# Gate weights of a conditioned feed-forward block: prepared from transposed units by VectorE and GpSimd in place of TensorE's weight rounds

## The chip, the core and the metric

The kernel runs on one core of a Trainium2 chip. Its time is the device time of one launch in microseconds. It was run three times before the change, and once more under the hardware profiler.

## The reference

The input x has 16 batches of 512 tokens by 512 features. Each batch has a profile number that picks the weights of a small conditioning block (512 to 128 to 512 with a relu, a residual, a layer norm with gain and bias). Its result h goes through a feed-forward block with fake quantisation, and x is added:

```python
def act_qdq(x):                       # one scale for the whole tensor
    scale = max(max(abs(x)) / 32767, 1e-12)
    return clip(round(x / scale), -32768, 32767) * scale
def lpbq_dequant(w):                  # one scale for each block of 32 inputs, 4 bits
    wb = w.reshape(O, I // 32, 32)
    s = maximum(max(abs(wb), axis=-1, keepdims=True) / 7, 1e-12)
    return (clip(round(wb / s), -8, 7) * s).reshape(O, I)
z = relu(h0 @ Wd[profile] + bd);  y = h0 + z @ Wu[profile] + bu       # h0 is x of a batch
h = layernorm(y) * g + b
h = act_qdq(h)
up   = act_qdq(h @ lpbq_dequant(w_up).T)          # 512 -> 1536
gate = act_qdq(h @ lpbq_dequant(w_gate).T)        # 512 -> 1536
gate = act_qdq(gate * fixed_qdq_u16(sigmoid(gate)))
out  = x + act_qdq(gate * up) @ lpbq_dequant(w_down).T
```

The whole-tensor scales force stages: all of h before its scale is known, all of gate and of up before theirs.

## The kernel before

The work is written by hand, engine by engine; each engine runs its own list in order, and semaphores tie the lists together. Stages in order of time: conditioning of the 16 batches (to 229 us, where the maximum over h is spread to all partitions), the gate products (from 232.3 us to about 675), the up products, and the down products.

The gate product is done in the Strassen-Winograd way: seven products on blocks of a quarter's size in place of eight. For this each of six pieces of the gate weights (three parts of 512 outputs, two halves `kt` of a part) must be at hand as seven 128x128 matrices for each of two column groups `g`: the blocks A11, A12, A21, A22 and three or four sums of them, each split into a high half-precision part and a remainder. They lie in `wgs`, one piece after the other.

Before the change these matrices are made during the conditioning stage. The weights arrive in their own layout, outputs on partitions (`nat[0]`, also used for the block maxima, `L1063`), in three parts of 128x2048:

- VectorE multiplies a part by the reciprocals of its scales to int16 (`part_quant`, L1099, passes 4, 6, 8),
- ScalarE turns it to half precision (`part_float`, L709),
- GpSimd multiplies by the scales (`part_values`, L632, passes 5, 7, 9),
- ScalarE takes the high half (`part_upper`, L715) and GpSimd the remainder (`part_lower`, L639, one pass later),
- TensorE, in passes 8 to 13, transposes and adds in one: `part_round` multiplies each block with rows of `signs`, which hold identity matrices of either sign and zeros, 28 matmuls in all (L1697), into the four PSUM banks that the transposes of h use too,
- ScalarE (`evac_round`, L721, L722) and VectorE (`lower_round`, L1115, L1116) move the sums from PSUM into `wgs` as high and low parts, and only then may TensorE transpose h (`part_evac`).

The conditioning stage is a loop over batches b. In pass b TensorE runs `z_mm(b + 1)` (L1664, eight matmul records), the round if there is one, `y_mm(b)` (L1677 and L1679, two pairs of token tiles, three PSUM banks in turn), and `transposes(b - 1)` (L1687). VectorE runs `stats(b)`: four additions of x (L1139, the first starts as soon as y's first tile is there), four batch-norm statistics (L1143), five small instructions to the variance; then `reduce_h(b - 2)` (L1173, a maximum), `shifts(b)` (L1169, a 128x4 instruction that needs GpSimd's reciprocal root `rstd`, L665), and the weight work of the pass. ScalarE runs relu (L733), the round's copies, `evac_h` (L748), `norm` (L740). SP issues the loads of batch b + 3 once `y_mm(b)` is done: activations (L372), down weights (L379), and in the same turn the up weights and bias, x, and the small columns. In front of some of them stand waits for the weight work, since the buffers `nat[0]` and `part_16` lie in the slots of batches 11 to 15.

The scales themselves: block maxima in passes 1 and 2, the scales in pass 2, and their reciprocals and roundings in pass 3 (ended by L1091, semaphore `scales_ok`). The weights for up and down are prepared later, during the gate products, in the way that the change takes over for gate: `load_half` issues one load of transposed weights and eight loads that spread a row of scales or reciprocals over 32 partitions each (L403, L406), and `w_quant_u` multiplies twice (L1107, L1109).

## Time and profile before

| | us |
|---|---|
| median of three runs | 1647.79 |
| lowest and highest run | 1642.36, 1647.85 |
| the profiled execution | 1645.46 |
| its span, first to last instruction | 1643.7 |
| TensorE busy in the span | 1601.2 (97%) |
| VectorE busy | 1365.8 (83%) |
| ScalarE busy | 984.1 (60%) |
| GpSimd busy | 219.9 (13%) |

The first two rows are of plain runs, the others of the one execution that was recorded; every duration below is from that one. Busy shares are means over stages with different limits, so a stage is read from its own stretch. In the page's 40 slices (41 us each) TensorE is at 8 or 9 tenths in the first six and at 9 in nearly all others; VectorE is at 9, 8, 7, 7 tenths in slices two to five. PE stands for TensorE, DVE for VectorE, ACT for ScalarE, POOL for GpSimd; a "q" behind a name is the engine's queue. L1139 is line 1139 of the kernel before.

### The profile page before, as it was taken

To read this page: it belongs to the slowest core of one execution; us is meant where nothing else is said; L and a number is where in the kernel's file an instruction comes from. 1 tells how busy PE (TensorE), PEld (TensorE's weight loads), DVE (VectorE), ACT (ScalarE), POOL (GpSimd) and SP (SyncE) were. 2 spreads that over 40 slices of the span, in tenths; PEclk is the share of its full clock that TensorE was granted. 3 is DMA by queue.
4 is the path that set the end of the run, shared out by engine and by line. 5 is a ranking of instruction groups with operands and counts; after the bars stand their busy time and mean duration, and the time that the engine had idled before them with its cause. 6 is when DMAs were issued, how large, how long until landed. Compare 5 with 4: busy or idle time off the path is not lost.

```text
span 1643.7 us, 19532 instructions
## 1 busy us (share of the span) xinstructions
PE 1601.2 (97%) x7206; PEld 730.3 (44%) x7206; DVE 1365.8 (83%) x1495; ACT 984.1 (60%) x776; POOL 219.9 (13%) x153
## 2 busy tenths in 40 slices
PE   8888989999999999999999999999998999999999
PEld 3444444444444444444444444444443344444444
DVE  4987788898899988699988888888769889999972
ACT  2565566333233423498878778777587676767630
POOL 1044000000010100041211211100000221322121
PEclk9999989999999999999999999999999999999999
DMA  9662502553457666697877877777797666756611
GB/s 352 232 231 90 199 1 102 205 182 125 170 177 209 204 222 221 242 318 267 272 262 258 266 260 262 256 253 252 276 355 284 230 247 243 282 218 256 244 64 52
DMA packets 107215, 363.36 MB, mean 221 GB/s; under 512 B 11954, under 2 KB 18674, under 8 KB 87682
## 3 DMA queue, kind: packets, MB, share of 16 engines
q1 hardware_dynamic: 98418, 345.59, 60.0%
q10 hardware_dynamic: 8720, 16.78, 2.8%
q8 instruction: 44, 0.72, 0.2%
q14 instruction: 33, 0.27, 0.1%
HBM read 216.16 MB, written 146.17 MB: 220 GB/s over the span
## 4 chain that ended last, share of the span: by engine, by line
PE 78%; DVE 10%; ACT 4%; issue 3%; DMA 2%; POOL 1%; SPq 0%; DVEq 0%; ACTq 0%; POOLq 0%
PE psum L1758 10%; PE psum L1760 10%; PE psum L1759 10%; PE psum L1802 9%; PE psum L1804 9%; PE psum L1803 9%; PE psum L1873 6%; PE psum L1875 6%; PE psum L1874 6%; DVE wgs L1516 2%; PE psum L1679 2%; PE psum L1664 2%; DMA hmem<-up_scr 2%; DVE hmax L1173 1%; ACT hmem L974 1%
## 5 line engine op out<-in xcount | busy, mean ns | idle before, releaser
L1758 PE MATMUL psum<-hmem 128*128 128x512 f16 x768 | 291.1, 379 | 0.1
L1759 PE MATMUL psum<-hmem 128*128 128x512 f16 x768 | 291.1, 379 | 0.0
L1760 PE MATMUL psum<-hmem 128*128 128x512 f16 x768 | 291.1, 379 | 0.0
L1802 PE MATMUL psum<-hmem,wgs 128*128 128x512 f16 x672 | 254.7, 379 | 1.3 <-DVE hmem L1288 0.8
L1804 PE MATMUL psum<-hmem,wgs 128*128 128x512 f16 x672 | 254.7, 379 | 0.0
L1803 PE MATMUL psum<-hmem,wgs 128*128 128x512 f16 x672 | 254.7, 379 | 0.0
L1873 PE MATMUL psum<-hmem 128*128 128x512 f16 x532 | 203.5, 383 | 8.6 <-ACT hmem L989 4.4
L1874 PE MATMUL psum<-hmem 128*128 128x512 f16 x532 | 203.5, 382 | 0.0
L1875 PE MATMUL psum<-hmem 128*128 128x512 f16 x532 | 203.2, 382 | 0.0
L1227 DVE CUSTOM_DVE_ANT_0 hmem<-psum,hmem 128x512 f32<-128x512 f32 x192 | 127.6, 688 | 39.8 <-PE psum L1804 37.4
L1419 DVE TENSOR_REDUCE umax<-hmem 128x2048 f32 (+1 forms) x47 | 107.4, 2286 | 45.2 <-ACT wgs L899 40.4
L773 ACT ACTIVATE hmem<-psum 128x2048 f32<-128x2048 f32 x47 | 88.1, 1875 | 73.9 <-PE psum L1760 73.9
L940 ACT ACTIVATE wgs<-hmem,K 128x2048 int16<-128x2048 f32 x48 | 95.3, 1998 | 55.5 <-DMA hmem<-up_scr 31.2
L1758 PEld LDWEIGHTS psum<-hmem 128*128 128x128 f16 x768 | 75.1, 98 | 91.0 <-issue 0.6
L1760 PEld LDWEIGHTS psum<-hmem 128*128 128x128 f16 x768 | 75.1, 98 | 90.7
L1759 PEld LDWEIGHTS psum<-hmem 128*128 128x128 f16 x768 | 75.1, 98 | 90.5
L1249 DVE TENSOR_REDUCE gabs<-hmem 128x1 f32<-128x1024 f32 x96 | 112.6, 1215 | 3.3
L878 ACT ACTIVATE wgs<-hmem,K 128x2048 int16<-128x2048 f32 x48 | 95.6, 1992 | 15.8 <-DVE hmem L1410 8.5
L1802 PEld LDWEIGHTS psum<-hmem,wgs 128*128 128x128 f16 x672 | 65.7, 98 | 82.4 <-DVE hmem L1288 1.8
L1804 PEld LDWEIGHTS psum<-hmem,wgs 128*128 128x128 f16 x672 | 65.7, 98 | 79.3
L1803 PEld LDWEIGHTS psum<-hmem,wgs 128*128 128x128 f16 x672 | 65.7, 98 | 78.7
L1564 DVE TENSOR_TENSOR hmem<-hmem 128x2048 f16<-128x2048 f16 x61 | 85.5, 1428 | 15.4 <-PE psum L1875 15.3
(211 smaller groups left out, 2653.8 us busy)
## 6 DMA issues: line engine op xcount, KB each, us to landing
gate_scr<-hmem SPq DMA_DIRECT2D x48, 1024.0 KB, 5.0
hmem<-gate_scr SPq DMA_DIRECT2D x48, 1024.0 KB, 7.2
hmem<-up_scr SPq DMA_DIRECT2D x48, 1024.0 KB, 6.6
up_scr<-hmem SPq DMA_DIRECT2D x47, 1024.0 KB, 4.6
hmem<-xT_in SPq DMA_DIRECT2D x16, 1024.0 KB, 5.4
hmem<-x_in SPq DMA_DIRECT2D x16, 1024.0 KB, 6.2
wgs<-g_scr SPq DMA_DIRECT2D x32, 512.0 KB, 6.7
hmem<-xT_in SPq DMA_DIRECT2D x32, 512.0 KB, 4.4
```

The costliest lines, as they stand in the source:

```text
L1227: V.tensor_tensor_reduce(view[:, at * S:(at + 1) * S], bank[:, g, :], view[:, copy_at * S:(copy_at + 1) * S], 1.0, 0.0, ALU.add, ALU.max, ...
L1249: V.tensor_reduce(gabs[:, col_:col_ + 1], g_raw[n % 2][:, g, u, :], AX.X, ALU.max, apply_absolute_value=True).then_inc(g_abs, 1)
L1419: V.tensor_reduce(umax[:, bass.ds(n, 1)], raw[h], AX.X, ALU.max, apply_absolute_value=True)
L1758: T.matmul(half[m % 2][:, o, :], hi, ah, start=(kt == 0), stop=False)
L1759: T.matmul(half[m % 2][:, o, :], hi, al, start=False, stop=False)
L1760: last = T.matmul(half[m % 2][:, o, :], lo, ah, start=False, stop=(kt == HK - 1))
L1802: T.matmul(bank[:, g, :], hi, mh, start=first, stop=False, skip_group_check=chained)
L1803: T.matmul(bank[:, g, :], hi, ml, start=False, stop=False, skip_group_check=chained)
L1804: last = T.matmul(bank[:, g, :], lo, mh, start=False, stop=(kt == 1), skip_group_check=chained)
L1873: T.matmul(bank[:, g, :], hi, mh, start=first, stop=False, skip_group_check=chained)
L1874: T.matmul(bank[:, g, :], hi, ml, start=False, stop=False, skip_group_check=chained)
L1875: last = T.matmul(bank[:, g, :], lo, mh, start=False, stop=end, skip_group_check=chained)
```

## The change

The host now gives the gate weights a second time, transposed and cut into six units of 128x1024 (inputs on partitions; for each column group the blocks A12, A11, A21, A22 side by side), and the block maxima come from an array in that same order, so that a scale's row can be spread over 32 partitions. For each unit d:

- SP loads the unit and eight broadcasts (`load_gate_unit`), after having written scales and reciprocals out once (`spill_gate_scales`, pass 3). Loads stand at the end of SP's passes 3, 4, 5, 6, 7 and 9; there are two buffers, one in the slots of batches 13 to 15 and one in the still free part of `wgs`, and units 2, 3, 4 and 5 wait until an earlier unit's lower half is done.
- VectorE multiplies twice (`unit_quant`, passes 4 to 8 and 10).
- GpSimd makes the four sums (`gate_sums`).
- In the next pass ScalarE writes the high parts (`gate_upper`) and VectorE the low parts (`gate_lower`, now behind the shift).

TensorE's rounds, `signs`, ScalarE's `part_float` and `part_upper` and GpSimd's `part_values` and `part_lower` are gone. On SP the activations of batch 13 now wait for the products of the last unit, and those of batch 14 for its lower half. Two of the seven matrices have changed places or sign, which is why one combination of the activations (`combine`, n = 4) subtracts the other way round.

```diff
-        quant_at = {4 + 2 * p: p for p in range(NG)}
-        values_at = {5 + 2 * p: p for p in range(NG)}
-        lower_at = {6 + 2 * p: p for p in range(NG)}
-        round_at = {8 + r: (r // 2, r % 2) for r in range(2 * NG)}
+        quant_at = {4: 0, 5: 1, 6: 2, 7: 3, 8: 4, 10: 5}
+        split_at = {b + 1: d for b, d in quant_at.items()}
+        unit_load_at = {3: 0, 4: 1, 5: 2, 6: 3, 7: 4, 9: 5}
+        unit_free = {2: 1, 3: 2, 4: 3, 5: 5}
+        unit_use = {0: 1, 2: 2, 4: 3, 5: 4, 1: 1, 3: 2}
 
...
+
+            def spill_gate_scales():
+
+                sp.wait_ge(scales_ok, 1)
+                sp.dma_start(s_scr[2], nat_c[0]).then_inc(scr_out, 16)
+                sp.dma_start(r_scr[2], nat_r[0]).then_inc(scr_out, 16)
+                sp.wait_ge(scr_out, 32)
+
+            def load_gate_unit(d):
+
+                if d in unit_free:
+                    sp.wait_ge(w_lo, unit_free[d])
+                p = buf_of(d)
+                sp.dma_start(part_mats(d, 1, 5), two(wgu[d])).then_inc(w_in[p], 16)
+                for dst, scr in ((unit_buf[p][1], r_scr), (unit_buf[p][2], s_scr)):
+                    rows = scr[2].rearrange("p n -> (p n)").rearrange("(u q c) -> u q c", q=4, c=GC)
+                    for q in range(4):
+                        sp.dma_start(dst[32 * q:32 * q + 32, :], rows[d, q].partition_broadcast(BLK)).then_inc(w_in[p], 16)
 
...
                         sp.wait_ge(scales_ok, 1)
-                    if b + 3 in (11, 12, 13):
-                        sp.wait_ge(prep_lo, b - 7)
-                    if b + 3 in (14, 15):
-                        sp.wait_ge(prep_w, b - 9)
+                    if b + 3 == 13:
+                        sp.wait_ge(w_val, 6)
+                    if b + 3 == 14:
+                        sp.wait_ge(w_lo, 6)
                     load_xT(b + 3)
                     load_wd(b + 3)
                 if b + 2 < B:
@@ -460,6 +482,10 @@
                     load_col(b + 3)
                 if b == 0:
                     load_blocks(0, 0, [2])
+                if b == 3:
+                    spill_gate_scales()
+                if b in unit_load_at:
+                    load_gate_unit(unit_load_at[b])
             sp.wait_ge(y_done, 4 * B)
...
+            def gate_sums(d):
+
+                s4, a12, a11, a21, a22, s1, s2, s3 = [part_mats(d, n, n + 1) for n in range(8)]
+                pool.wait_ge(w_val, d + 1)
+                nc.gpsimd.tensor_tensor(s1, a21, a22, ALU.add).then_inc(w_sum, 1)
+                nc.gpsimd.tensor_tensor(s3, a11, a21, ALU.subtract).then_inc(w_sum, 1)
+                pool.wait_ge(w_sum, 4 * d + 1)
+                nc.gpsimd.tensor_tensor(s2, s1, a11, ALU.subtract).then_inc(w_sum, 1)
+                pool.wait_ge(w_sum, 4 * d + 3)
+                nc.gpsimd.tensor_tensor(s4, a12, s2, ALU.subtract).then_inc(w_sum, 1)
 
...
-            def part_float(p):
-                act.wait_ge(prep_q, p + 1)
-                nc.scalar.activation(part_16[p % 2], part_q[p % 2], ACT.Copy).then_inc(part_f16, 1)
-
-            def part_upper(p):
-                act.wait_ge(prep_w, p + 1)
-                for kt in range(2):
-                    hi = part_half(p, kt, 0).rearrange("p (a c) -> p a c", c=P)
-                    last = nc.scalar.activation(hi, by_kt(nat[0][p], kt), ACT.Copy)
-                last.then_inc(prep_hi, 1)
-
-            def evac_round(p, kt):
-                act.wait_ge(part_tr, 2 * p + kt + 1)
-                hi = wgs[:, 2 * p + kt, 0:1792].rearrange("p (q c) -> p q c", q=2)
-                nc.scalar.activation(hi[:, :, 0:512], part_ps[0], ACT.Copy, scale=4.0)
-                nc.scalar.activation(hi[:, :, 512:896], part_ps[1], ACT.Copy).then_inc(part_hi_ok, 1)
+            def gate_upper(d):
+                act.wait_ge(w_sum, 4 * d + 4)
+                hi = two(wgs[:, d, 0:1792])
+                nc.scalar.activation(hi[:, :, 0:512], part_mats(d, 4, 8), ACT.Copy, scale=4.0)
+                nc.scalar.activation(hi[:, :, 512:896], part_mats(d, 0, 3), ACT.Copy).then_inc(w_hi, 1)
 
...
-                if b in quant_at:
-                    part_float(quant_at[b])
-                if b in values_at:
-                    part_upper(values_at[b])
             evac_h(B - 2)
             norm(B - 1, range(2, ST))
...
-            def part_quant(p):
-
-                scale = nat_r[0][:, p * 64:(p + 1) * 64].rearrange("p (i b) -> p i b", i=NB).unsqueeze(3)
-                wait(dve, prep_w, p - 1)
-                V.tensor_tensor(part_q[p % 2].rearrange("p (i b e) -> p i b e", i=NB, e=BLK),
-                                nat[0][p].rearrange("p (i b e) -> p i b e", i=NB, e=BLK),
-                                scale.to_broadcast([P, NB, H // BLK, BLK]), ALU.mult).then_inc(prep_q, 1)
+            def unit_quant(d):
+
+                p = buf_of(d)
+                dve.wait_ge(w_in[p], 144 * unit_use[d])
+                V.tensor_tensor(two(unit_buf[p][3]), part_mats(d, 1, 5), two(unit_buf[p][1]), ALU.mult).then_inc(w_q, 1)
+                dve.wait_ge(w_q, d + 1)
+                V.tensor_tensor(part_mats(d, 1, 5), two(unit_buf[p][3]), two(unit_buf[p][2]), ALU.mult).then_inc(w_val, 1)
 
...
-            def lower_round(p, kt):
-                dve.wait_ge(part_hi_ok, 2 * p + kt + 1)
-                hi, lo = [wgs[:, 2 * p + kt, n * 1792:(n + 1) * 1792].rearrange("p (q c) -> p q c", q=2) for n in range(2)]
-                V.scalar_tensor_tensor(lo[:, :, 0:512], part_ps[0], 4.0, hi[:, :, 0:512], ALU.mult, ALU.subtract)
-                V.scalar_tensor_tensor(lo[:, :, 512:896], part_ps[1], 1.0, hi[:, :, 512:896],
-                                       ALU.mult, ALU.subtract).then_inc(part_evac, 1)
+            def gate_lower(d):
+
+                dve.wait_ge(w_hi, d + 1)
+                hi, lo = [two(wgs[:, d, n * 1792:(n + 1) * 1792]) for n in range(2)]
+                V.scalar_tensor_tensor(lo[:, :, 0:512], part_mats(d, 4, 8), 4.0, hi[:, :, 0:512], ALU.mult, ALU.subtract)
+                V.tensor_tensor(lo[:, :, 512:896], part_mats(d, 0, 3), hi[:, :, 512:896], ALU.subtract).then_inc(w_lo, 1)
 
             V.memset(k("mg"), 1536.0)
...
                 add(0)
                 add(1)
-                if b in round_at:
-                    lower_round(*round_at[b])
                 bn(0)
...
+                if b in split_at:
+                    gate_lower(split_at[b])
                 if b in quant_at:
-                    part_quant(quant_at[b])
+                    unit_quant(quant_at[b])
             stats(B - 1)
...
                 ta, tb = t_next if i else t_first
                 dst, a, b = {1: (ta, quadrant(i, 0, 1), quadrant(i, 0, 0)), 2: (tb, quadrant(i, 1, 1), ta),
-                             3: (ta, quadrant(i, 1, 1), quadrant(i, 0, 1)), 4: (tb, tb, quadrant(i, 1, 0))}[n]
+                             3: (ta, quadrant(i, 1, 1), quadrant(i, 0, 1)), 4: (tb, quadrant(i, 1, 0), tb)}[n]
...
                 z_mm(b + 1)
-                if b in round_at:
-                    pe.wait_ge(h_evac, 4 * (b - 1))
-                    if b == 8:
-                        pe.wait_ge(filler_ok, 2)
-                    part_round(*round_at[b])
                 y_mm(b)
-                if b in round_at:
-                    pe.wait_ge(part_evac, b - 7)
                 transposes(b - 1)
             y_mm(B - 1)
...
+            pe.wait_ge(w_lo, 1)
             for _ in range(24):
                 keep_busy(0, wgs[:, 0, 0:P], wgs[:, 0, 0:S])
             pe.wait_ge(h_evac, 4 * B)
-            pe.wait_ge(part_evac, 2 * NG)
+            pe.wait_ge(w_lo, 2 * NG)
 
             def product(n, k_):
 
                 i, part = n // NG, n % NG
-                mat = {4: 0, 5: 1, 6: 2, 7: 3, 2: 4, 3: 5, 1: 6}[k_]
+                mat = {4: 0, 5: 1, 6: 2, 7: 3, 3: 4, 2: 5, 1: 6}[k_]
                 bank = {1: x_bank, 6: x_bank, 5: x_bank, 7: y_bank, 4: y_bank, 2: z_bank, 3: w_bank}[k_]
                 chained = k_ in (6, 5, 4)
                 pe.wait_ge(m_ok, m_count(i, k_))
...
-    def blocks_out(w):
-        return np.reshape(np.transpose(np.reshape(w, (I // P, P, H)), (1, 0, 2)), (P, NS * BLK))
+    def slices_gate(w):
+        v = np.transpose(np.reshape(np.transpose(w, (1, 0)), (2, 2, P, NG, 2, 2, P)), (3, 1, 2, 4, 0, 5, 6))
+        v = np.stack([v[:, :, :, :, 1, 0], v[:, :, :, :, 0, 0], v[:, :, :, :, 0, 1], v[:, :, :, :, 1, 1]], axis=4)
+        return np.reshape(v, (2 * NG, P, GC))
+
+    def blocks_gate(w):
+        v = np.reshape(slices_gate(w), (2 * NG, 4, BLK, GC))
+        return np.reshape(np.transpose(v, (0, 1, 3, 2)), (P, NS * BLK))
 
```

How it moves instructions is seen best in one pass of each engine. VectorE's list around pass 5 before: the end of the statistics, the maximum (L1173), the shift (L1169), and at once the additions of pass 6 (L1139).

```order
L1159 SCALAR_TENSOR_TENSOR hmem<-hmem 128x4
L1161 SCALAR_TENSOR_TENSOR hmem<-hmem 128x4
L1163 SCALAR_TENSOR_TENSOR hmem<-hmem 128x4
L1173 TENSOR_REDUCE hmax<-hmem 128x1
L1169 SCALAR_TENSOR_TENSOR hmem<-hmem 128x4
L1139 TENSOR_TENSOR hmem<-psum,hmem 128x512 x2
L1143 BN_STATS hmem<-hmem 128x6
L1139 TENSOR_TENSOR hmem<-psum,hmem 128x512
```

VectorE's list at the same place in the changed kernel. Its lines are shifted by a few: L1170 is the maximum, L1166 the shift, L1115 and L1116 the lower half of unit 0, L1098 and L1100 the two products of unit 1, L1138 the additions of the next pass.

```order
L1156 SCALAR_TENSOR_TENSOR hmem<-hmem 128x4
L1158 SCALAR_TENSOR_TENSOR hmem<-hmem 128x4
L1160 SCALAR_TENSOR_TENSOR hmem<-hmem 128x4
L1170 TENSOR_REDUCE hmax<-hmem 128x1
L1166 SCALAR_TENSOR_TENSOR hmem<-hmem 128x4
L1115 SCALAR_TENSOR_TENSOR wgs<-hmem,wgs 128x2x512
L1116 TENSOR_TENSOR wgs<-hmem,wgs 128x2x384
L1098 TENSOR_TENSOR wgs<-wgs 128x1024
L1100 TENSOR_TENSOR wgs<-wgs 128x2x512
L1138 TENSOR_TENSOR hmem<-psum,hmem 128x512 x2
```

Four instructions have come in between the shift of a pass and the first addition of the next one.

TensorE's list in pass 9 before: the end of the second round (L1697), `y_mm` (L1677, L1679), the transposes (L1687) and the next `z_mm` (L1664).

```order
L1697 MATMUL psum<-wgs 128x384
L1697 MATMUL psum<-wgs 128x128
L1677 MATMUL psum<-hmem,ones 128x512 x2
L1679 MATMUL psum<-hmem 128x512 x2
L1677 MATMUL psum<-hmem,ones 128x512 x2
L1679 MATMUL psum<-hmem 128x512 x2
L1687 MATMUL psum<-ident,hmem 128x128 x16
L1664 MATMUL psum<-hmem 128x512 x4
```

TensorE's list in the same passes of the changed kernel: L1660 is `z_mm`, L1673 and L1675 are `y_mm`, L1683 the transposes.

```order
L1660 MATMUL psum<-hmem 128x512 x4
L1673 MATMUL psum<-hmem,ones 128x512 x2
L1675 MATMUL psum<-hmem 128x512 x2
L1673 MATMUL psum<-hmem,ones 128x512 x2
L1675 MATMUL psum<-hmem 128x512 x2
L1683 MATMUL psum<-ident,hmem 128x128 x16
L1660 MATMUL psum<-hmem 128x512 x4
```

Between `z_mm` and `y_mm` nothing is left.

GpSimd's list in passes 5 to 7 before: the reciprocal roots (L665), the products by the scales (L632) and the remainders (L639).

```order
L665 TENSOR_TENSOR hmem<-hmem 128x4 x3
L632 TENSOR_TENSOR hmem<-hmem 128x2048
L665 TENSOR_TENSOR hmem<-hmem 128x4
L639 TENSOR_TENSOR wgs<-hmem,wgs 128x1024 x2
L665 TENSOR_TENSOR hmem<-hmem 128x4
```

GpSimd's list in the changed kernel from pass 3 on (L681 is the reciprocal root, L651 to L656 are the sums of units 0 and 1).

```order
L681 TENSOR_TENSOR hmem<-hmem 128x4 x2
L651 TENSOR_TENSOR hmem<-hmem 128x2x128
L652 TENSOR_TENSOR hmem<-hmem 128x2x128
L654 TENSOR_TENSOR hmem<-hmem 128x2x128
L656 TENSOR_TENSOR hmem<-hmem 128x2x128
L681 TENSOR_TENSOR hmem<-hmem 128x4
L651 TENSOR_TENSOR wgs<-wgs 128x2x128
```

A pass has now four short sums ahead of the next pass's root, where it had one or two long instructions behind its own.

## Rows read from the trace of the kernel before

**Rows 1.** Windows of two stretches: busy us (instructions) of each engine, clock, DMA share, GB/s.

```profile
105.20:199.20 94.00, 84.29 (x386) 45.30 (x385) 66.89 (x103) 53.26 (x72) 23.78 (x12) 0.96 0.48 168
...
232.30:1643.70 1411.40, 1394.58 (x6427) 628.22 (x6426) 1193.06 (x1204) 860.73 (x612) 172.84 (x112) 1.00 0.64 225
```

**Rows 2.** Chain of waits, pass 13: start us, us, what.

```profile
183.53 1.97 PE psum L1687 x16
185.49 3.44 PE psum L1664 x8
188.93 3.27 PE psum L1697 x28
...
195.37 1.13 DVE wgs L1115
196.50 0.88 DVE wgs L1116
...
197.43 1.97 PE psum L1687 x16
```

**Rows 3.** Timeline of TensorE: start, us, line, operation, [idle before <-releaser].

```profile
36.62 3.60 PE L1664 MATMUL psum<-hmem 128*128 128x512 f32 x8
...
46.70 3.60 PE L1664 MATMUL psum<-hmem 128*128 128x512 f32 x8
...
57.45 0.56 PE L1677 MATMUL psum<-hmem,ones 3*128 3x512 bf16 x1 [4.38 <-DVE hmem L1139]
57.94 3.46 PE L1679 MATMUL psum<-hmem 128*128 128x512 f32 x4
...
199.23 3.60 PE L1664 MATMUL psum<-hmem 128*128 128x512 f32 x8
```

**Rows 4.** Timeline of VectorE: first additions of passes, and two shifts.

```profile
68.50 1.28 DVE L1139 TENSOR_TENSOR hmem<-psum,hmem 128x512 f32<-128x512 f32 x2
...
76.52 0.15 DVE L1169 SCALAR_TENSOR_TENSOR hmem<-hmem 128x4 f32<-128x4 f32 x1
...
78.79 1.28 DVE L1139 TENSOR_TENSOR hmem<-psum,hmem 128x512 f32<-128x512 f32 x2
...
86.82 2.60 DVE L1169 SCALAR_TENSOR_TENSOR hmem<-hmem 128x4 f32<-128x4 f32 x1
...
204.52 1.48 DVE L1139 TENSOR_TENSOR hmem<-psum,hmem 128x512 f32<-128x512 f32 x2 [0.70 <-PE psum L1679]
...
212.78 1.28 DVE L1139 TENSOR_TENSOR hmem<-psum,hmem 128x512 f32<-128x512 f32 x2
```

**Rows 5.** Timeline of GpSimd: its product of pass 5.

```profile
85.76 3.64 POOL L632 TENSOR_TENSOR hmem<-hmem 128x2048 f32<-128x2048 f16 x1
```

**Rows 6.** By source line: xcount, duration ns min/median/max, first and last start.

```profile
L1107 DVE TENSOR_TENSOR hmem<-hmem x16: 951/956/959, 461.5 to 662.3; 128x768 int16<-128x768 f32 x16
...
L651 POOL TENSOR_TENSOR hmem<-hmem x12: 456/584/1095, 705.1 to 1034.4; 128x128 f32<-128x128 f32 x12
```

**Rows 7.** Timeline of SP, DMA issues: batch loads, and four broadcasts of other weights.

```profile
71.57 0.39 SPq L372 DMA_DIRECT2D hmem<-xT_in  x1
72.70 0.34 SPq L379 DMA_DIRECT2D hmem<-down_w  x1
...
437.53 1.82 SPq L406 DMA_DIRECT2D hmem<-r_scr  x4
```

**Rows 8.** Line L406, landing: the four from 437.5 us, then all 128.

```profile
DMA to landing us min/median/max: 3.1/3.2/3.2
...
DMA to landing us min/median/max: 2.4/3.9/6.0
```

**Rows 9.** DMA issues of the page: count, KB each, median us to landing.

```profile
hmem<-down_w SPq DMA_DIRECT2D x15, 256.0 KB, 4.9
...
r_scr<-hmem SPq DMA_DIRECT2D x2, 96.0 KB, 2.9
```

**Rows 10.** Windows, a stretch with two sets of such loads.

```profile
541.00:552.00 11.00, 11.00 (x53) 4.99 (x52) 9.08 (x15) 4.80 (x7) 0.00 (x0) 1.00 0.98 267
```

99 lines of the change are left out of this document (30 added, 69 removed).

## The prediction

> **What bounds the kernel now.** First the table of stretches: from 232.3 us on TensorE is busy 1394.6 of 1411.4 us at a granted clock of 1.00, while in 105.2 to 199.2 it is busy only 84.3 of 94.0 [rows 1]. Everything the change touches lies before 229 us, in the conditioning stage, and what follows keeps its instructions but for one subtraction with its operands swapped. So the question is only when the gate products can start.
>
> That stage is a loop over the batches; call one turn of it pass b, and s(b) the start of its first addition on VectorE. The chain of waits through pass 13 shows what sets a pass with a round: transposes 1.97, the z product 3.44, the weight round 3.27, first pair of y tiles, an addition, then VectorE's two lower halves 1.13 and 0.88, after which TensorE may transpose again [rows 2]. From one transposition to the next that is 197.43 - 183.53 = 13.9 us. Without a round TensorE runs z, y and transposes without a gap: z starts at 36.62 and 46.70, 10.1 us [rows 3]. VectorE's own base, from the first addition to the end of the shift, is 76.52 + 0.07 - 68.50 = 8.1 us, so it hides under those 10.1 [rows 4]. Six passes, 8 to 13, hold a round, and they take the whole 94.0 us of rows 1, 15.7 each, against 10.1 without: 33.6 us stand on the path for the rounds and what is joined to them. That is the most the change can bring there.
>
> **What is added, and where.** I count from s(4) = 68.50 to s(15), which is 212.78 before: 144.3 us [rows 4].
> VectorE, per unit: two products over 1024 columns. The nearest row is the same pair's first product over 768 columns, 0.956 us [rows 6]; scaled it is 1.27, less some 0.08 of overlap, so 2.4 for the pair with the wait between. Both ends: 2 x 0.956 = 1.9 if only the columns' share grew little, 2 x 1.27 + 0.1 = 2.6. Then the lower halves, of the shape of rows 2: 1.13 + 0.88 = 2.0. They had been between two additions and stand now behind the shift; reading SBUF in place of PSUM I price them the same (0 to 0.2 more, as scaled from the 768-column product).
> So a pass that has both is 8.1 + 2.0 + 2.4 = 12.5 us, over TensorE's 10.1: VectorE becomes the bound in passes 5 to 8. Pass 9 (lower only) is 10.1, pass 10 (products only) 10.5, passes 11, 12 and 13 are 10.1, and 14 to 15 is 212.78 - 204.52 = 8.3 as before [rows 4].
>
> What goes: the 2048-column product of three passes, the half-precision copies on ScalarE, GpSimd's long products and remainders. With these also goes a wait: in pass 5 the shift, a 4-column instruction, takes 2.60 us, 86.82 to 89.34, which is just until GpSimd's product of 3.64 us from 85.76 on has ended [rows 4, 5]. In the new order GpSimd has nothing long there: its four sums need the products, start with the next pass, and run beside additions that read PSUM. One sum of 128 columns has a median of 0.584 us and a maximum of 1.095 [rows 6]; four of 256 I put at 3 us (2.3 to 4.4), over by s + 4.4, and the lower half is due only at s + 8.1. I price them at 0. If that cover failed, the excess over 8.1 less ScalarE's 1.8 would fall on VectorE.
> The Trainium skill, "SBUF — State Buffer", section "Who interferes with whom", speaks against the change here: a VectorE instruction with two SBUF inputs contends with a GpSimd one that reads SBUF, and the later blocks until the first has ended. The trace agrees (2.60 us for 4 columns). All four new VectorE instructions of a unit have two SBUF inputs; by the rule the cost is nevertheless 0, as long as the sums are over before the lower halves; by an unordered meeting it would be up to 1 us a unit, 6 in all.
>
> ScalarE's copies of a unit (they were 1.6 us before too, from PSUM) stand between relu and the four evacuations; that engine has over 3 us free in a 12.5 us pass. 0.
>
> **DMAs and the waits on them.** A unit is nine transfers on SP. The same nine for the other weights show four broadcasts issued in 1.82 us [rows 7], so 0.4 + 2 x 1.82 = 4.0 for the nine; a transfer lands 3.2 us after its issue when the queue is quiet, 6.0 at most [rows 8]. Here a broadcast carries 128 KB in place of 96, while the queue was 0.98 busy at 267 GB/s with such loads in it [rows 10]: 1.05 MB at 267 GB/s is 3.9, hardly over its issue time. I take L, from the first issue to the last landing, as 3.6 + 3.2 + 1.0 = 7.8 us (6.8 to 9.6).
> Unit 0: the scales are ready at 68.5; SP sends them out, the second at 69.2, it lands after 2.9 [rows 9], 72.1; plus L is 79.9. VectorE asks at 76.6, waits 3.3 us, and pass 4 becomes 8.1 + 3.3 + 2.4 = 13.8.
> Unit 1 has no such wait: issued after SP's ordinary loads, near 81 to 85, due at 92.
> Units 2, 3, 4 may be issued when the lower half two units back is done and are due just behind the next lower half, so a full pass, 12.5, stands against L: 4.7 us spare. Unit 5 is issued at s(9) + 10.1 and due at s(10) + 8.1, 8.1 later: 0.3 spare, price 0 (to 1.8).
> Behind SP's new waits stand batch loads. The activations of batch 13 now wait for the products of unit 5, s(10) + 10.5. Its down weights go out 1.1 later [rows 7] and land after 4.9 [rows 9]: s(10) + 16.5. The z product wants them 5.3 us before s(12) (199.23 against 204.52, [rows 3, 4]), at s(10) + 15.3. Wait: 1.2. Batch 14 waits for the lower half of unit 5, s(11) + 10.1, lands by s(11) + 16.1 and is due at s(11) + 16.2 once pass 12 starts 1.2 late: 0.
> The Trainium skill, same page, section "Can I just issue two DMAs to hit both halves?", says that only a transfer over all 128 partitions uses all 16 ports. The broadcasts fill 32 partitions each. As an estimate from that page's 196 GB/s for part of the partitions, 1.05 MB would take 5.4 us, L would be 9.1 and the sum 2.6 us worse (units 0 and 5). No run here shows such a transfer by itself.
>
> **Clock.** After 4.38 us of idleness TensorE's y pair took 3.46 us in place of 1.98, the lower of its two levels (1.2 and 2.4 GHz) for a while [rows 3]. Pass 4 to 5 has such a gap; I add 1.5 us for it, and 0 for the 2.4 us gaps of passes 5 to 8.
>
> **The sum.** 13.8 (pass 4) + 4 x 12.5 + 10.1 + 10.5 + 3 x 10.1 + 8.3 = 123.0; with 1.2 and 1.5, 125.7. Before 144.3: 18.6 us saved. The profiled execution took 1645.46 us (span 1643.7); 1645.5 - 18.6 = 1627. The median of the three runs is 1647.79, 2.3 above, the lowest 1642.36.
>
> **Rivals.**
> Clock: if the gaps of passes 5 to 8 also bring the lower level, TensorE's 10.1 us would grow by 1.5 for each pair run low, twice a pass and some for z, about 4, past 12.5 by 1.9. Five such passes are 9 us: 1636. For it: rows 3. Against it: gaps are half as long as the 4.38.
> Loads as the bound, the other side: passes 5 to 8 cannot be shorter than L. The extra is 2(L - 7.8) + 3(L - 12.5); it eats the 18.6 at L = 14.3 and gives slower by over 0.5% (8.2 us more) from L = 16.0. At L = 18 it is 36.9, and the time 1664. For it: in passes 4 to 8 each pass moves 2.6 MB plus 1.6 MB, 4.2 MB in 12.5 us, 336 GB/s, against 267 at a busy share of 0.98 [rows 10]; at 267 a pass would be 15.7. Against it: the stretch of rows 10 had stores in it, and passes 9 to 14 give prefetch room. A milder form, passes of 15.7 in 5 to 8, costs 13 us: 1640, about no change.
> No gain from rounds: if the rounds filled idle time only, 1645. The chain of waits speaks against it, since they stand on it [rows 2].
> Better: TensorE's pass alone, no wait for unit 0, products at 1.9: 1621.
>
> **Chances.** The forecast with its own spread 0.74 (1619 to 1635); clock 0.11; mild load bound or no gain 0.10; loads well over a pass 0.05. About 0.5% is what a measurement of this kernel can tell from no change, 8 us: the first two cases are faster, of the third a part. Faster 0.87, same 0.08, slower 0.05. The range 1619 to 1639 leaves out the last two cases.
>
> **What would show it.** Right: no round in TensorE's list; starts of the first addition 12.5 apart from pass 5 to 9 and 10.1 after; VectorE's first product of unit 0 waiting some 3 us for a broadcast; shifts all at 0.15 us but where the engines meet; s(15) near 194; everything later shifted as a block. Wrong: products waiting for broadcasts in every pass (loads bound), TensorE's clock under 0.9 in 80 to 135 us, z of batch 13 waiting over 3 us, or a later stage that starts earlier and ends no earlier.

## The result, and the profile after

| us | before | after |
|---|---|---|
| median (runs) | 1646.55 (6) | 1635.31 (6) |
| lowest, highest | 1642.36, 1647.85 | 1630.5, 1642.21 |
| profiled execution, span | 1645.46, 1643.7 | 1642.21, 1640.4 |
| s(4) to s(15) | 144.3 | 138.4 |

The ratio is 0.9944, 95% interval [0.9928, 0.9961]: 9.2 us faster by the ratio and 11.2 by the medians, where 18.6 were forecast. The three runs shown ahead of the prediction are among the six of the kernel before. The profiled execution of the changed kernel was the slowest of its six. In the traces the stretch s(4) to s(15) gives 5.9 of the 18.6 expected.

The windows, over the same 94 us as before [rows 1] (busy us of each engine, clock, DMA share, GB/s):

```profile
105.20:199.20 94.00, 83.28 (x264) 39.49 (x263) 76.92 (x128) 53.91 (x76) 19.42 (x24) 0.91 0.82 254
```

TensorE has 264 matmuls for 386, yet is busy for 83.3 us against 84.3. The main reason is that the same 94 us now hold about seven and a half passes where they held six; the rest is slower matmuls, as the granted clock fell from 0.96 to 0.91. The DMA share rose from 0.48 to 0.82.

VectorE's timeline, unit 0 and then pass 6 into 7 (in brackets the idle time before, and what ended it):

```profile
81.46 1.22 DVE L1098 TENSOR_TENSOR hmem<-hmem 128x1024 int16<-128x1024 f32 x1 [4.17 <-DMA hmem<-s_scr]
...
107.60 0.15 DVE L1166 SCALAR_TENSOR_TENSOR hmem<-hmem 128x4 f32<-128x4 f32 x1
107.67 1.22 DVE L1115 SCALAR_TENSOR_TENSOR wgs<-wgs 128x1024 f16<-128x1024 f32 x1
108.80 0.95 DVE L1116 TENSOR_TENSOR wgs<-wgs 128x768 f16<-128x768 f32 x1
111.50 1.23 DVE L1098 TENSOR_TENSOR hmem<-hmem 128x1024 int16<-128x1024 f32 x1 [1.75 <-DMA hmem<-s_scr]
112.76 1.22 DVE L1100 TENSOR_TENSOR hmem<-hmem 128x1024 f32<-128x1024 int16 x1
113.91 1.28 DVE L1138 TENSOR_TENSOR hmem<-psum,hmem 128x512 f32<-128x512 f32 x2
...
117.29 0.69 DVE L1138 TENSOR_TENSOR hmem<-psum,hmem 128x512 f32<-128x512 f32 x1 [1.50 <-PE psum L1675]
...
119.00 0.69 DVE L1138 TENSOR_TENSOR hmem<-psum,hmem 128x512 f32<-128x512 f32 x1 [0.42 <-PE psum L1675]
...
129.17 1.28 DVE L1138 TENSOR_TENSOR hmem<-psum,hmem 128x512 f32<-128x512 f32 x2
```

The shift takes 0.15 us (it had taken 2.60 [rows 4]); lower halves and products cost what was priced. Three waits have come or grown: one for a broadcast of scales (1.75), and two (1.50, which had been 0.34, and 0.42) for y tiles. Why the y tiles are late stands in TensorE's timeline of that pass; its last row is z of batch 13:

```profile
114.64 0.60 PE L1673 MATMUL psum<-hmem,ones 3*128 3x512 bf16 x1 [3.76 <-DVE hmem L1138]
115.18 3.78 PE L1675 MATMUL psum<-hmem 128*128 128x512 f32 x4
...
124.94 1.98 PE L1675 MATMUL psum<-hmem 128*128 128x512 f32 x4
...
173.75 3.67 PE L1660 MATMUL psum<-hmem 128*128 128x512 f32 x8 [1.73 <-DMA hmem<-xT_in]
```

TensorE waits 3.76 us for the first addition to free a PSUM bank; the y pair behind the gap takes 3.78 us, the first pair of the next pass 1.98: the lower and the higher level of its clock. VectorE's waits summed over 65 to 160 us (total us, times, longest) hold both causes:

```profile
DVE hmem L1138 <- PE psum L1675: 9.5, 12, 1.5
DVE hmem L1098 <- DMA hmem<-s_scr: 7.5, 3, 4.2
DVE wgs L1098 <- DMA wgs<-s_scr: 1.0, 1, 1.0
```

The landing times of the eight broadcasts of unit 2, and of all 48 (us from issue, min/median/max), against 3.1/3.2/3.2 before [rows 8]:

```profile
DMA to landing us min/median/max: 7.5/8.1/11.7
...
DMA to landing us min/median/max: 4.1/7.6/12.7
```

And the DMA engines from 96 to 112 us in 40 slices of 0.4 us, busy tenths and GB/s:

```profile
DMA  9999999999999999998999998999999999999999
GB/s 379 389 382 397 389 389 384 397 379 369 365 380 380 380 385 236 205 154 180 246 225 215 215 220 225 225 205 261 179 195 251 230 230 282 282 338 338 369 387 382
```

The engines are busy throughout, but move 380 GB/s for six microseconds and then 154 to 282 for eight. The 267 GB/s of [rows 10], on which the prediction stood, was a mean over two such rates. These are the DMA engines of the kernel before from 541 to 552 us:

```profile
DMA  0099999998998969999999999999999997999989
GB/s 0 0 447 402 387 417 417 343 343 164 223 209 164 238 194 391 424 402 380 358 156 201 279 224 212 279 224 212 279 224 212 201 246 201 391 402 268 179 168 224
```

### The profile page after: what moved, and what is told of

The parts are those of the page before. It is cut to its first block, busy times and chain, and to the rows that moved or that the text cites. A ratio compares the mean times of both kernels' runs of the same rounds, so it can differ in the third digit from the quotient of the medians.

```text
span 1640.4 us, 19248 instructions
## 1 busy us (share of the span) xinstructions
PE 1589.3 (97%) x7038; PEld 718.6 (44%) x7038; DVE 1364.4 (83%) x1503; ACT 973.2 (59%) x767; POOL 208.2 (13%) x162
## 4 chain that ended last, share of the span: by engine, by line
PE 80%; DVE 8%; DMA 5%; issue 3%; ACT 3%; POOL 1%; SPq 1%; DVEq 0%; ACTq 0%; POOLq 0%
PE psum L1723 10%; PE psum L1725 10%; PE psum L1724 10%; PE psum L1768 9%; PE psum L1769 9%; PE psum L1770 9%; PE psum L1839 6%; PE psum L1840 6%; PE psum L1841 6%; PE psum L1675 3%; PE psum L1660 2%; DVE wgs L1512 2%; DMA hmem<-s_scr 2%; DMA hmem<-up_scr 2%; POOL hmem L710 1%
## 5 line engine op out<-in xcount | busy, mean ns | idle before, releaser
L1768 PE MATMUL psum<-hmem,wgs 128*128 128x512 f16 x672 | 255.4, 380 | 3.5 <-ACT hmem L799 2.5
L1768 PEld LDWEIGHTS psum<-hmem,wgs 128*128 128x128 f16 x672 | 65.9, 98 | 85.1 <-issue 4.1
```

What stands on the lines that cost most here:

```text
L1768: T.matmul(bank[:, g, :], hi, mh, start=first, stop=False, skip_group_check=chained)
```

## The experiments

All stretches are s(4) to s(15) of one profiled execution each. The middle columns are VectorE's waits from 65 to 160 us: for loads, and for y tiles. Ratios are to the kernel before on the same chip.

| kernel | s(4) to s(15) | loads | y tiles | median us | ratio, interval |
|---|---|---|---|---|---|
| after | 138.4 | 8.5 | 9.5 | 1635.31 | 0.9944 [0.9928, 0.9961] |
| after_again | 138.9 | 8.8 | 9.4 | 1632.6 | 0.9927 [0.9914, 0.994] |
| after_third | 138.9 | 8.3 | 9.9 | 1634.54 | 0.993 [0.9913, 0.9946] |
| e4 (rounds cut short) | 143.8 | 0 | 2.7 | 1643.57 | 1.0001 [0.999, 1.0011] |
| e1 (fewer broadcasts) | 129.5 | 4.0 | 6.4 | 1626.4 | 0.9909 [0.9891, 0.9926] |
| e2 (gaps filled) | 137.7 | 12.3 | 4.7 | 1638.97 | 0.9972 [0.9962, 0.9982] |
| e5 (e1 and e2) | 131.3 | 7.3 | 4.9 | 1630.38 | 0.9918 [0.9903, 0.9933] |
| e3 (products later) | 138.4 | 11.0 | 6.5 | 1629.1 | 0.9904 [0.9885, 0.9924] |
| e3_again | 133.1 | 10.0 | 2.8 | 1630.15 | 0.991 [0.9894, 0.9927] |
| e7 (e1 and e3) | 125.7 | 4.3 | 2.7 | 1623.0 | 0.9874 [0.986, 0.9889] |
| e8 (one transfer) | 185.9 | 38.1 | 7.0 | 1685.2 | 1.0247 [1.0234, 1.0261] |
| e9 (e8 and e3) | 181.6 | 39.1 | 2.5 | 1678.69 | 1.0206 [1.0192, 1.0219] |
| e10 (rows in turn) | 137.0 | 7.9 | 8.1 | 1634.49 | 0.9947 [0.9934, 0.996] |
| e11 (four copies) | 135.4 | 6.8 | 8.4 | 1632.23 | 0.9933 [0.9921, 0.9945] |
| e12 (e11 and e3) | 130.6 | 8.1 | 2.9 | 1630.27 | 0.9916 [0.989, 0.9943] |
| e12_again | 130.8 | 7.1 | 3.2 | 1632.72 | 0.9925 [0.9907, 0.9943] |
| e13 (weight rows) | 136.5 | 8.2 | 6.5 | | |
| e16 (full loads) | 131.6 | 1.7 | 9.9 | | |
| e17 (one row for all) | 126.4 | 1.8 | 5.7 | 1625.88 | 0.9884 [0.9865, 0.9903] |

**Were the rounds' matmuls the cost?** e4 is the kernel before with 4 matmuls of 512 columns in place of the 28 of a round, so that the sums are left out.

```diff
-                for q in range(2): ...            # 28 matmuls
+                for bank in range(4):
+                    last = T.matmul(psum[:, ptr + bank, :], signs[:, 0, :],
+                                    part_half(p, kt, 0)[:, 0:4 * P], start=True, stop=True)
```

> The kernel before with the 28 matmuls of each round replaced by four of 128x512 (the sums are left out, so the gate weights are wrong); all copies, waits and orders stay. It tells how much of the 33.6 us was TensorE's work and how much the chain of copies behind it. From the forecast's chain: 3.27 less about 0.9 a round, 6 rounds: 14 us less. If the rounds filled time in which TensorE would wait anyway (as in passes 8 to 10, where gaps of 3 us stand behind the round's copies), it is less: the copies wait for relu and the products before them, about 7 us.

The stretch stayed at 143.8 us, so neither of the expected savings (14 and 7 us) came. In TensorE's timeline a round is 1.03 us, but the transposes behind the one before still wait for VectorE's lower halves:

```profile
116.90 3.68 PE L1687 MATMUL psum<-ident,hmem 128*128 128x128 f32 x16 [5.85 <-DVE wgs L1116]
120.37 4.71 PE L1664 MATMUL psum<-hmem 128*128 128x512 f32 x8
124.92 1.03 PE L1702 MATMUL psum<-wgs 128*128 128x512 f16 x4
```

Part of what was saved also went into slower matmuls. After the gap of 5.85 us the sixteen transposes take 3.68 us where they take 1.97 at the higher level, and the granted clock from 105 to 200 us is 0.91 against 0.96 before.

What a pass with a round waits for is its chain of copies. The chain of waits runs through ScalarE there, one copy of this weight work after the other, and VectorE behind them:

```profile
110.66 1.89 ACT wgs L715 x2
112.56 0.57 ACT hmem L733
113.13 0.91 ACT wgs L721
114.03 0.70 ACT wgs L722
...
114.76 1.22 DVE wgs L1115
```

The prediction's way of reading the 33.6 us ("for the rounds and what is joined to them") holds, by the second half of it. The change removes both, and e4 shows that shorter matmuls alone bring nothing, with the clock as it then is.

**Loads or clock?** e1 issues the eight broadcasts for units 0 and 1 only; the later units use the scales of those, with the same work. e2 fills TensorE's gap in passes 5 to 9 with idle matmuls. e5 does both.

```diff
-for dst, scr in (...):
+for dst, scr in (...) if d < 2 else ():                    # e1
...
+if first and warm_at.get(b):                               # e2, in y_mm, ahead of the second pair
+    for _ in range(warm_at[b]):                            # 9 in pass 5, 5 in passes 6 to 9
+        T.matmul(psum[:, ptr, 0:S // 2], hT[b + 1][:, 0, 0:P], hT[b + 1][:, 0, 0:S // 2], ...)
```

> The changed kernel with the eight broadcasts of scales loaded for units 0 and 1 only; units 2 to 5 take what lies in the buffers (their values are wrong, their work is the same). The first addition of pass 4 to that of pass 15 took 138.4 us in the changed kernel. Theory L (the loads fill the DMA engines and VectorE waits for them): the waits of 1.75, 1.00 and 1.55 us before the products of units 2, 3 and 4 go, nothing else: 134.1 us. Theory C (TensorE's lower clock after its gaps is what makes the passes long, and the gaps come from VectorE's own work): the waits go too, but passes 5 to 8 stay at 14.1 or more, since the second y pair still takes over 3.4 us. Theory LC (the waits make the gaps long enough for the lower clock): passes 5 to 8 fall to the forecast 12.5 and the stretch to about 127 us.

> The changed kernel with short matmuls on data at hand (128x256, f32) put in front of the second y pair, nine in pass 5 and five in passes 6 to 9, so that TensorE has no long gap there; all loads as they are. Theory C: the second y pair takes 1.98 us in each pass, VectorE no longer idles 1.5 us before its third addition, and each of passes 5 to 9 is shorter by some 1.6 us: the stretch from 138.4 to about 130.5. Theory L: the time moves into the waits for the broadcasts, which land when the DMA engines have moved 4.2 MB a pass, so passes stay near 15 and the stretch falls by under 2 us.

> Both edits at once, fewer broadcasts (values of units 2 to 5 wrong, work the same) and filled gaps. Both theories: passes 5 to 8 at VectorE's own sum of 12.5 us, the stretch near 127 us (13.8 + 4 x 12.5 + 10.1 + 10.5 + 30.3 + 8.3 = 123, and 1 to 4 for unit 0 and batch 13). If it stays over 132, VectorE's sum or something not named was mispriced.

e1's waits for loads, all but 0.4 us of them for unit 0:

```profile
DVE hmem L1098 <- DMA hmem<-s_scr: 3.6, 1, 3.6
```

Its DMA engines from 110 to 122 us, slices of 0.3 us, where only ordinary loads run, at 375 to 437 in the nineteen slices in the middle:

```profile
DMA  0000099877999999999999999999998799962000
GB/s 0 0 0 0 7 157 150 96 109 239 430 410 396 396 437 382 382 403 423 396 403 393 416 382 403 375 389 396 375 332 221 221 253 382 396 266 96 0 0 0
```

Without the later broadcasts the waits for loads end with unit 1 and the stretch is 8.9 us shorter, twice the 4.3 us of waits for loads that went (theory L had put it at 134.1, theory LC at 127). Passes 6 and 7 fall to 12.9 and 12.5 us, for there TensorE's gaps fall to 1.60 and 1.00 us. Pass 8 stays at 14.2, with a gap of 2.25 us and a y pair of 3.78. So waits for loads also lengthen the gaps, but a pair at the lower level can come without them. e2's waits in the same view read otherwise:

```profile
DVE hmem L1098 <- DMA hmem<-s_scr: 8.1, 4, 4.0
DVE hmem L1138 <- PE psum L1681: 4.7, 9, 1.5
DVE wgs L1098 <- DMA wgs<-s_scr: 4.2, 2, 2.6
```

Filling halved the waits for y tiles (9.5 to 4.7), and of the 4.8 us gained 3.8 came back as waits for loads (8.5 to 12.3). While the loads set the pass, an engine that catches up only waits longer at the next broadcast. In e5 filling brought nothing either (131.3 us where 127 was expected): the loads that are left, of units 0 and 1, take 7.3 us of waits there. (e2's median is above the changed kernel's although its stretch is not longer; no trace of these shows where.)

**Room for the loads.** e3 moves the products of units 0 to 4 behind the second addition of the next pass. e7 is e1 and e3 together.

```diff
                 add(0)
                 add(1)
+                if 5 <= b <= 9:
+                    unit_quant(b - 5)
```

> The changed kernel with VectorE's two products of units 0 to 4 moved from the end of a pass to behind the second addition of the next one (unit 5 stays). There they run beside TensorE's second y pair, so VectorE's idleness before its third addition (0.34 us, 1.5 and 0.4 at the lower clock) goes, TensorE's gap no longer holds the products, and a unit may land 1.3 us later. If the passes are VectorE's sum: 12.1 a pass; if they are set by the loads (4.2 MB a pass): about 14; the stretch 133 by loads, 127 by VectorE's sum.

> Broadcasts for units 0 and 1 only (later units use the scales of these, so values are wrong and the work is the same), and the products of units 0 to 4 moved behind the second addition of the next pass. Loads as the bound alone (theory L): no wait for loads from unit 2 on, passes 7 to 9 near 12.5 and all the stretch near 127 to 129. Clock and the meeting of the engines as a second cause (theory C): TensorE gets its first y pair's banks back late as the products now stand between the additions, the y pairs stay at the lower clock, the stretch is 130 or more as with fewer broadcasts alone (129.5), time 1625 to 1628.

e7 is the stage without the load limit from unit 2 on, and its stretch is 125.7 us (theory L had it near 127 to 129). That this is the forecast's length to the tenth is chance: its order differs, and so do its passes (13.0, 15.9 and 12.1 three times for 5 to 9). Its waits:

```profile
DVE wgs L1098 <- DMA wgs<-s_scr: 3.7, 1, 3.7
DVE hmem L1138 <- PE psum L1677: 2.7, 4, 1.7
DVE hmem L1098 <- DMA hmem<-s_scr: 0.6, 1, 0.6
```

e3 keeps the loads: 138.4 us in one trace, 133.1 in the other (133 was expected by the loads), while both of its medians lie about 4 us under the changed kernel's on the same chip. Its products wait inside a pass, beside y, so fewer y tiles come late.

> The changed kernel itself, again, on the chip of the three edits beside it. The first six plain runs spread from 1630.5 to 1642.2, against 1642.4 to 1647.9 for the kernel before, and the profiled one was the slowest. Theory S (which passes meet TensorE's lower clock, and how the loads fall, differs from launch to launch): the stretch from pass 4 to 15 comes out some us other than 138.4, with other passes at the lower clock. If the spread came from the later stages, the stretch is 138.4 again within 1 us.

> The changed kernel itself, a third time, beside the next two on one chip: 1632 to 1635, s(4) to s(15) 138 to 139.

> The products of units 0 to 4 behind the second addition of the next pass, a second time. If the loads alone set the passes: same as the changed kernel within 2 us (1631 to 1635). If the 3.5 us seen between them in an earlier call (1629.1 against 1632.6) is real: 1629.

**Why are the loads slow?** e8 replaces four broadcasts of 32 partitions by one transfer over 128; e9 adds e3 to it.

```diff
-for q in range(4):
-    sp.dma_start(dst[32 * q:32 * q + 32, :], rows[d, q].partition_broadcast(BLK))
+sp.dma_start(dst, rows[d].unsqueeze(1).to_broadcast([4, BLK, GC]))
```

> The changed kernel with each set of four broadcasts (32 partitions each) issued as one transfer over 128 partitions: the same bytes, three issues a unit in place of nine. Theory P (a transfer over 32 partitions cannot use all of the DMA path, so the bytes go slower): the units land sooner, the waits of VectorE shrink from 4.2, 1.75, 1.00, 1.55 us to near 2 and 0 for the rest, and passes 5 to 8 come to 13 us; the stretch to about 130, as in the run with fewer broadcasts (129.5). Theory B (the bytes themselves fill the engines): only the issue time goes, unit 0 waits 2 to 3 us less, the other waits stay near 1 to 1.5, stretch 135.

> Both: one transfer for four broadcasts, and the products behind the second addition. If the two costs are separate, the gains add: unit 0 no wait to speak of, passes 5 to 8 at 12.1, the stretch 122 to 126 and the time near 1622. If the bytes bound the passes whatever the form of the transfers, it stays at 130 or above.

Both expectations missed: passes 4 to 8 took 22 to 25 us in e8, and passes 5 to 9 took 21 to 24 in e9. e8 from 94 to 99 us, while one such transfer runs almost alone:

```profile
DMA  8623222222222222222222222322222232322232
GB/s 344 246 98 115 90 115 98 98 115 82 107 98 107 98 98 115 98 98 98 115 82 115 82 115 98 101 98 98 115 82 115 83 116 82 101 115 82 98 117 98
```

Two to three tenths of the engines' time is busy, at about 100 GB/s (a mean share of 0.27 and 101 GB/s from 95 us on). The source's outermost dimension has four rows, and four of sixteen engines is what such a share would be. The Trainium skill, "DMA: Bandwidth & Descriptors", section "Rules for kernel authors", states that rule: an outermost dimension of fewer than 16 confines a transfer to at most that many engines. The trace agrees in the share, 0.27.

Then the slow 225 GB/s at full share. Five kernels take the source and the destination apart. e10 keeps the 32-partition transfers but reads sixteen rows in turn; e11 first makes four copies of each row in DRAM and then fills 128 partitions from 16 rows (all values right, e12 adds e3); e13 reads 32 different rows of weights; e16 uses two ordinary loads of 512 KB; e17 spreads one row over all 128 partitions. In e10 and e17 the factors are those of other blocks. In e13 and e16 they are weights; that makes the gate weights zero, for which the later stages take another branch (2526.06 and 2523.66 us in all), so only the stretch counts.

```diff
+sp.dma_start(dst[32*q:32*q+32, :], flat[at:at+16].unsqueeze(1).to_broadcast([16, 2, GC]))   # e10
+sp.dma_start(dst, src16.unsqueeze(1).to_broadcast([16, 8, GC]))                             # e11
+sp.dma_start(dst[32*q:32*q+32, :], wgu[(d + 1) % 6][32*q:32*q+32, :])                       # e13
+sp.dma_start(dst, wgu[(d + 1) % 6])                                                         # e16
+sp.dma_start(dst, rows[d, 0].partition_broadcast(P))                                        # e17
```

> Each broadcast of 32 partitions reads sixteen different rows of the scales, each twice, in place of one row 32 times; number, size and destination of the transfers stay. The scales so stand with the wrong blocks, the work is the same. In the changed kernel the transfers with broadcasts in them run at about 225 GB/s, the ordinary loads at about 385. Theory S (one row read over and over is what is slow): the 225 GB/s stretches go, passes 5 to 8 fall from 15.3 to about 13.3 us, s(4) to s(15) is near 131, the time near that with fewer broadcasts (1626). Theory D (32 partitions as a destination are what is slow): 225 GB/s stays, s(4) to s(15) stays at 138 to 139 and the time at 1632 to 1635.

> Units 1 to 5: a copy within DRAM first makes four copies of each row of scales, then one transfer over 128 partitions for each of the two scale tiles, whose source has 16 rows as its outermost dimension, each row read eight times. All values are right. The single transfer over 128 partitions with four rows as its outermost dimension ran at 100 GB/s with a quarter of the DMA engines busy. Theory Q (the outermost dimension of the source says how many DMA engines share a transfer): with 16 rows all of them work, and the share is near 1 all through. Then by theory D (32 partitions as destination slow) 385 GB/s, passes 5 to 8 near 13.3, the stretch near 132, the time near 1627; by theory S (a row read repeatedly is slow) 225 GB/s stays and with it 138, 1633. If theory Q is wrong, the share is at 0.25 again and the time near 1680.

> The four copies in DRAM and the products behind the second addition of the next pass, together; all values right. If the sixteen-row transfers are fast (theories Q and D): the products have a fifth of a pass more until they are due, no wait for loads from unit 1 on, the stretch near 130, time near 1624. If not fast but not slow either (S): 138 as with the products moved alone, 1629 to 1632.

> The eight transfers of 32 partitions of a unit read 32 different rows of 4 KB each of another unit's weights, in place of one row of scales 32 times. Number, size and destination stay; the products so get wrong factors, the work is the same. Theory A (the source is what is slow: many reads of few KB of DRAM, 4 KB with broadcasts, 64 KB with the rows in turn): no stretches at 225 GB/s any more, about 385 all through, passes 5 to 8 near 13.3 us, s(4) to s(15) near 131 to 133, time near 1627. Theory B (transfers that fill only 32 partitions at a time, or rows of 4 KB, are slow whatever their source): 225 GB/s stays, the stretch 138, 1632 to 1635.

> In place of the eight broadcasts of a unit, two ordinary loads of 512 KB over all 128 partitions, of another unit's weights: as many bytes, each read once. The products get wrong factors, and as these make the gate weights zero, the later stages take the kernel's other branch (some 2526 us in all, as with rows of 32 partitions), so only s(4) to s(15) counts. Theory D+S (both a destination of 32 partitions and a source read repeatedly hold a transfer to 225 GB/s): no stretch under 300 GB/s with the DMA engines busy, passes 5 to 8 near 12.8 to 13.3 us, s(4) to s(15) near 129 to 131. Theory V (the slow rate belongs to these bytes as such, their destination tiles or the load of a unit): 225 GB/s stays and passes of 14.2 with it.

> In place of a unit's eight broadcasts of 32 partitions, two broadcasts of one row of scales to all 128 partitions (three quarters of the partitions so get another block's scale; the work is the same). The bytes of the other kernels, 1.05 MB a unit, and the same row read 128 times. Theory S (a source read repeatedly is what keeps the rows-of-sixteen version at 235 GB/s): slow again, 235 GB/s or less, passes 5 to 8 of 14 to 16 us, the stretch 135 to 139, time 1632 or more. Theory P (only the destination matters: which partitions the sixteen engines write at one time; a transfer whose outermost dimension are the 128 partitions spreads them as the ordinary loads do, four partitions at a time, which a split into 16 groups of 8 partitions did not): as the ordinary loads in place of broadcasts, no stretch under 300 GB/s with the engines busy, passes 5 to 8 near 13.8, the stretch near 131.6, time 1627 to 1629.

> The four copies in DRAM with the products moved, a second time: by its stretch of 134.8 us against 138.4 some 3 us under the changed kernel, 1629 to 1631; if the start-up and the later stages hide that, no different from it.

e13, with 32 different rows into 32 partitions, has the slow stretch from 97 to 113 us, with the engines full:

```profile
DMA  9999999899999999999999999999999999999999
GB/s 367 395 400 328 220 154 174 195 241 236 184 236 256 210 266 215 246 271 220 261 307 379 389 379 389 384 376 397 394 387 384 389 379 368 363 385 385 375 220 179
```

DMA rates of e11 from 97 to 113 us: the slow stretch is still there too, 5.6 us long, with the engines at 9 tenths in all slices but one.

```profile
GB/s 370 348 389 405 369 210 174 215 241 241 251 225 236 266 200 220 230 230 282 317 358 358 374 389 389 384 387 384 404 369 384 399 384 358 364 385 389 394 220 159
```

e16's engines from 90 to 106 us; the low slices are those with little work, and three at the start of the next loads (179 to 205 GB/s at 7 to 9 tenths):

```profile
DMA  9999999999999999999996300489799999999999
GB/s 369 379 384 389 379 387 389 394 389 379 384 369 353 385 394 415 410 404 410 394 430 277 143 20 31 128 179 179 205 374 404 389 307 358 405 399 399 397 389 374
```

Its only wait for loads is that of unit 0:

```profile
DVE hmem L1097 <- DMA hmem<-w_gate_units: 1.7, 1, 1.7
```

e17, which reads one row 128 times, from 76 to 144 us in slices of 1.7 us:

```profile
DMA  9999999999984999988679999993799950179999
GB/s 399 402 396 378 413 392 384 377 386 375 399 354 139 354 341 393 389 283 331 260 114 408 390 400 324 373 389 114 239 380 348 369 184 20 5 163 412 402 388 344
```

And its waits:

```profile
DVE hmem L1137 <- PE psum L1674: 5.7, 13, 0.9
DVE hmem L1097 <- DMA hmem<-s_scr: 1.8, 1, 1.8
```

Every slice of e17 under 324 GB/s here is one in which the engines are not full. So a source read repeatedly is not slow (e17), and 32 different rows do not help (e13): what decides is how a transfer lays its bytes over the partitions. With as many bytes the stretch falls by 12 us, to 126.4, and the time to 1625.88. The fast transfers have the 128 partitions as outermost dimension. The transfers of e13 are also smaller and more (eight of 128 KB for two of 512 KB); no run fills 128 partitions with transfers of 128 KB, so that their size plays no part is not shown. In e11 it is not the cause: its transfers have 512 KB and are slow. Its run spoke for the repeated source, until e17. Why e11 stays slow with 128 partitions is argued, not shown: its sixteen engines would each take eight neighbouring partitions. By the Trainium skill, "SBUF — State Buffer", section "Can I just issue two DMAs to hit both halves?", only a transfer over all 128 partitions uses all 16 ports; e11's transfers span all 128 and the rate stays at 174 to 282 GB/s, so how the partitions are dealt to the engines would count too.

Against what was expected: e10 (137.0 us) and e13 (136.5) came out slow, as their theories of the destination had it, at 1.4 to 2 us under the changed kernel's stretch. e11 has its engines full, as theory Q said, but neither of its stretches (132, 138): 135.4. e16 (131.6) is at the upper end of theory D+S, and e17 (126.4) 5 us under its theory P. e12 has near the stretch of the fast case (130.6 for 130), though its transfers are e11's.

e16 and e17 also show what the clock costs when no load is waited for. A gap and its y pair in e16:

```profile
122.75 0.60 PE L1672 MATMUL psum<-hmem,ones 3*128 3x512 bf16 x1 [1.92 <-DVE hmem L1137]
123.28 3.38 PE L1674 MATMUL psum<-hmem 128*128 128x512 f32 x4
```

Its passes 5 to 8 are 13.8 us. In e17, with gaps of 1.35 to 1.62 us in passes 6 to 8 and y pairs of 2.74 to 3.29, they are 12.9 to 13.6.

**A version that beats the changed kernel.** With all values right, e3 came out lower both times: 1629.1 against 1632.6, and 1630.15 (1629.29 to 1632.32) against 1634.54 (1630.57 to 1635.65). The runs overlap, so some 4 us are likely, not certain. e12 has the shorter stretch, yet in its second comparison only 1.8 us. One way to e17's rate with right values is 32 copies of each row in DRAM, 3 MB written for each of two arrays; that was not tried.

## Why the prediction was right or wrong

Measured against forecast: pass 4, 14.8 for 13.8; passes 5 to 8, 61.1 for 50.0 plus 1.5; pass 9, 11.6 for 10.1; pass 10, 10.7 for 10.5; pass 11, 11.9 for 11.3; the rest to a tenth. Of the 12.7 us missing, 9.6 lie in passes 5 to 8, 1.5 in pass 9 and 1.0 in pass 4. Two of the signs named for being wrong were there: products of units 2, 3 and 4 waited for broadcasts, and TensorE's clock was 0.80 in 80 to 135 us.

- **Where the time was, and that VectorE becomes the bound of a pass with both parts.** Right. Products 1.22 each, lower halves 1.22 and 0.95: a pass of 12.5 us is seen in e1's pass 7 (107.3 to 119.8). The whole remaining stage kept its length within what launches differ by.
- **GpSimd's sums at 0.** Right, by the cover named: four of 0.73 us, 98.41 to 101.31 in pass 6, beside the additions. The 2.60 us shift went. Whether they would contend with VectorE at another meeting was not tried.
- **L, the loads of a unit, at 7.8 us: the step that failed.** It was made of 3.2 us for the landing, taken from a quiet queue, and 267 GB/s, taken as the rate of the queue. In traffic a broadcast lands after 7.6 us (median) and 12.7 (longest), since SP's batch loads stand ahead in the same full queue. Unit 2's first issue is at 95.75 and its products start at 111.50: 15.7 us. VectorE was ready for them at 109.75. With it fell "4.7 us spare". Even unit 0, with little in the queue, took 9.5 us (71.94 to 81.46). The term also overlooked that the eight broadcasts hold the queue at 225 GB/s; as ordinary transfers they land 4.8 to 10.6 us after issue and no unit but the first waits (e17).
- **The clock at 0 for passes 5 to 8: the second that failed.** VectorE waited 1.92 us for late y tiles in passes 5, 7 and 8 and 1.49 in pass 6 (0.34 before). The rival had priced 1.9, but by another path: both y pairs and part of z at the lower level, so that TensorE's pass outgrows VectorE's (and 10.1 + 4 is past 12.5 by 1.6, not 1.9). In the trace only the second y pair is slow, and VectorE waits for it. That the two numbers are close is luck. TensorE's gaps were not the 2.4 us that I took them for but 4.50 in pass 5 and 2.1 to 3.8 after it, as waits for loads lengthen them. The clock also acts without the loads (e16: no wait for a load after unit 0, gaps of 1.89 to 2.04 us, y pairs of 3.38 to 3.78).
- **The rivals.** The milder form of the load bound, "passes of 15.7", came nearest: 14.4, 15.7, 15.3 and 15.8. But the clock is in these too. Pass 5 holds no wait for a load, and with the gaps filled (e2) passes 5 to 8 are 14.2 to 15.2. I gave it a tenth because I held the stores of [rows 10] for what made 267 GB/s slow; in the changed kernel's stage the same low rate stands with broadcasts and no such stores.
- **Ports.** What the prediction took from the Trainium skill, "SBUF — State Buffer", section "Can I just issue two DMAs to hit both halves?" (L 9.1, 2.6 us worse) pointed the right way and at the right transfers. The rate was some 225 GB/s where the page's figure, for 64 partitions, was 196, and the cost larger, since every unit was held, not units 0 and 5 alone.
- **Unit 0's wait 3.3, batch 13's 1.2.** Measured 4.17 and 1.73. Sizes off by half a microsecond to one.
- **"Everything later shifted as a block".** Only partly in the first trace. Gate products start at 226.3 for 232.3, the up products at 667.2 for 669.5 (the gate stage of the kernel before ends there, not near 675), so the gate stage took 440.9 us for 437.2: TensorE waited 2.5 us there for ScalarE (L1768 for L799, at 613.7 us). In the other two traces it took 437.1 and 437.5. From s(15) to the end the three traces of the changed kernel take 1432.9, 1429.9 and 1427.2 us, before 1430.9.

What stays open: the medians differ by 11.2 us, the stretch by 5.3 to 5.9. s(4) itself lies between 64.8 and 70.5 us in the traces, 68.5 before and 67.1 to 69.4 after, so the start-up and the later stages move a launch by a few us either way; with one trace of before I can't say which holds the other 5. The third trace, of an execution near the median (1635.08), is 10.5 us shorter than that of before: 1.4 ahead of s(4), 5.3 in the stretch, 3.8 behind s(15). The last is less than the three traces of the changed kernel differ there among themselves (5.7).

## What to carry to other kernels

A landing time from a quiet stretch is no price for a transfer that is queued behind megabytes: price it by the bytes ahead of it and look at the rate in slices, not by its mean. A DMA share of 1 does not say that the bytes flow: the same engines, always full, moved 225 or 385 GB/s by which transfers were in the queue. Where two waits take turns, cutting one lengthens the other until the one that sets the pace is gone.
